# A fused attention kernel: value-bank splitting respaced, reciprocals broadcast by another engine, key loads earlier

**Profiler page.** The page is one execution under the profiler, slowest core; times in us unless marked ns, Lnnn a source line. Parts: engine busy times, 40 slices in busy tenths (PEclk is TensorE's granted clock), DMA queues, the critical chain, the costliest instruction groups (busy, mean ns, idle before and its releaser), DMA issues.

```text
span 219.5 us, 5635 instructions
## 1 busy us (share of the span) xinstructions
PE 201.3 (92%) x2335; PEld 159.2 (73%) x2335; DVE 144.1 (66%) x261; ACT 144.3 (66%) x245; POOL 122.6 (56%) x98
## 2 busy tenths in 40 slices
PE   6879999999998986999999999989898977799993
PEld 6645557777776754877778859874695877799992
DVE  2689886866859584545888751658658867676512
ACT  2488788898977882765477796764744999281200
POOL 1129898799999999587744995072352144000000
PEclk9999999999999999999999999999999999999998
DMA  6993998999999999999779991897910007241001
GB/s 183 333 409 113 176 214 147 235 146 249 211 206 231 240 215 191 225 170 208 149 78 387 378 362 19 331 375 232 344 57 0 3 9 269 115 129 65 3 0 48
DMA packets 68601, 40.91 MB, mean 186 GB/s; under 512 B 54664, under 2 KB 64608, under 8 KB 68448
## 3 DMA queue, kind: packets, MB, share of 16 engines
q1 hardware_dynamic: 68576, 40.56, 73.3%
HBM read 26.66 MB, written 0.26 MB: 123 GB/s over the span
## 4 chain that ended last, share of the span: by engine, by line
PE 71%; DVE 12%; DMA 6%; ACT 4%; issue 3%; SPq 2%; POOL 1%; ACTq 0%
PE ps L639 18%; PE ps L604 16%; PE ps L753 7%; PE ps L791 6%; PE ps L692 5%; PE ps L541 5%; PE ps L707 4%; DMA region_t<-region 4%; DMA region_a<-in_L_xattn_Wq_dram 3%; DVE nmax L1282 3%; DVE region_v L1118 2%; PE ps L660 2%; PE ps L671 2%; PE ps L700 1%; DVE region_x L1118 1%
## 5 line engine op out<-in xcount | busy, mean ns | idle before, releaser
L1282 DVE TENSOR_REDUCE nmax<-ps 128x1 f32<-128x1024 f32 x32 | 39.1, 1221 | 20.1 <-PE ps L604 20.1
L639 PE MATMUL ps<-region_t,region_c 128*128 128x128 f16 x768 | 47.6, 219 | 3.3 <-DMA region_t<-region 1.9
L639 PEld LDWEIGHTS ps<-region_t,region_c 128*128 128x128 f16 x768 | 45.0, 98 | 7.2 <-DMA region_t<-region 3.2
L604 PE MATMUL ps<-region_x,region_q 128*128 128x512 f16 x192 | 46.5, 379 | 0.4 <-DVE region_q L1118 0.2
L459 POOL TENSOR_TENSOR region<-region_p,region 128x1024 f16<-128x1024 f32 x19 | 40.6, 2143 | 9.1 <-ACT region L955 8.8
L970 ACT ACTIVATE region_p<-ps,nbias 128x1024 f32<-128x1024 f32 x32 | 35.8, 1119 | 14.3 <-DVE nbias L1284 14.2
L604 PEld LDWEIGHTS ps<-region_x,region_q 128*128 128x128 f16 x192 | 17.3, 98 | 17.7 <-issue 1.3
L1120 DVE TENSOR_TENSOR region_t<-ps,region_t 128x512 f16<-128x512 f32 x34 | 22.1, 686 | 7.6 <-ACT region_t L916 4.7
L955 ACT CAST region<-region_p 128x1024 f16<-128x1024 f32 x18 | 18.8, 1046 | 5.2 <-DMA region_t<-region 4.0
L916 ACT CAST region_t<-ps 128x512 f16<-128x512 f32 x26 | 13.9, 587 | 6.4 <-PE ps L541 6.4
L541 PEld LDWEIGHTS ps<-ident,region_p 128*128 128x128 f32 x104 | 12.0, 140 | 2.4
(11 more groups left out here) (206 smaller groups left out, 377.2 us busy)
## 6 DMA issues: line engine op xcount, KB each, us to landing
region<-in_L_ffn_w_dram SPq DMA_DIRECT2D x4, 1024.0 KB, 9.6
region_k<-in_L_ffn_w_dram SPq DMA_DIRECT2D x4, 1024.0 KB, 9.1
region_q<-in_L_ffn_w_dram SPq DMA_DIRECT2D x4, 1024.0 KB, 10.5
region_c<-in_L_ffn_w_dram SPq DMA_DIRECT2D x4, 1024.0 KB, 5.2
ctx_in<-in_ctx_dram SPq DMA_DIRECT2D x4, 512.0 KB, 5.6
region_k<-in_L_attn_v_dram SPq DMA_DIRECT2D x1, 2048.0 KB, 12.6
region<-in_L_attn_k_dram SPq DMA_DIRECT2D x4, 512.0 KB, 5.3
region_a<-in_L_xattn_Wq_dram SPq DMA_DIRECT2D x2, 512.0 KB, 5.4
```

The lines of the kernel that those rows point to most:

```text
L604: mm = pe.matmul(score_ps(g)[:, half * BANK:(half + 1) * BANK], qt[:, qw, b, 2 * t:2 * t + 2, :], ctxT[:, b % 2, cw, half * BANK:(half + 1 ...
L639: mm = pe.matmul(bank(1, PV)[:, q * P:(q + 1) * P], ctx_sb[:, b, cw, c], pT[:, g % TURNED, pw, c, :], start=(c == 0 and cw + pw == 0), sto ...
L1282: dve.tensor_reduce(nmax[:, g:g + 1], score_ps(g), AX.X, ALU.max, negate=True).then_inc(nmax_ok, 1)
```

**Timings so far.**

| | us |
|---|---|
| median of 3 runs (lowest, highest) | 220.4 (220.26, 220.78) |
| profiled execution | 221.22 |
| its span in the profile | 219.5 |
| busy in the span: TensorE | 201.3 (92%) |
| VectorE | 144.1 (66%) |
| ScalarE | 144.3 (66%) |
| GpSimd | 122.6 (56%) |

**Task.**

```python
def xattn(q, kv, Wq, Wk, Wv, Wo, bo):        # 16 heads of 64
    qh, kh, vh = heads(q @ Wq), heads(kv @ Wk), heads(kv @ Wv)
    attn = softmax(einsum('bhnd,bhmd->bhnm', qh, kh) * 64 ** -0.5)
    return merge(einsum('bhnm,bhmd->bhnd', attn, vh)) @ Wo + bo

def bank(q, k, v):                            # k, v: 2048 x 256
    scores = einsum('btd,nd->btn', q, k)
    gated = gelu(scores / norm(scores, axis=-1) * sqrt(2048))
    return einsum('btn,no->bto', gated, v)

# x: (4, 64, 256); ctx_512: (4, 1024, 128); all float32
x = x + xattn(layernorm(x), ctx_512, Wq, Wk, Wv, Wo, bo)
x = x + bank(layernorm(x), bank_k, bank_v)
x = x + ffn(layernorm(x), router_w, w1, b1, w2, b2)   # 8 experts, each takes its top 17 tokens of a batch
```

**Patch.** The 12 operations on the bank's values, before at every second tile from 3 to 25, go to tiles 3, 4, 6, 7, 10, 13, 16, 17, 19, 22, 25 and 26. The reciprocals of groups 0 to 4 are formed one tile later, and their spreading over 64 columns is done by ScalarE (`widen`) and no longer by VectorE, for all eight groups; TensorE's transposes of groups 0 to 3 move one tile later too. The four loads of the bank's keys move from tiles 5, 8, 11 and 16 to tiles 0, 2, 8 and 11.

```diff
--- before.py
+++ after.py
@@ -222,7 +222,7 @@
         scored = sem("scored")
         maxed = sem("maxed")
         exped = sem("exped")
-        recip = sem("recip")
+        recip, widened = sem("recip"), sem("widened")
         misc_ps = sem("misc_ps")
         misc_act = sem("misc_act")
         pv_ps = sem("pv_ps")
@@ -276,7 +276,7 @@
         pe_tiles = [g for g in range(TILES) if g not in dma_tiles]
         STEPS = TILES + 2
         ctx_at = {9: 2, 18: 3}
-        k_load_at = {5: 0, 8: 1, 11: 2, 16: 3}
+        k_load_at = {0: 0, 2: 1, 8: 2, 11: 3}
         k_at = {12: 0, 15: 1, 21: 2, 24: 3}
         POOL_HI = 1
         staged_items = []
@@ -288,7 +288,7 @@
             return item_no[key] % STAGES
         def turned_count(key):
             return 16 * (item_no[key] // STAGES + 1)
-        v_ops = {3 + 2 * n: n for n in range(12)}
+        v_ops = {3: 0, 4: 1, 6: 2, 7: 3, 10: 4, 13: 5, 16: 6, 17: 7, 19: 8, 22: 9, 25: 10, 26: 11}
         def place(h):
             m, r = divmod(h, 2)
             return 2 * (4 * (m // 4) + 2 * (m // 2 % 2) + r) + m % 2
@@ -296,8 +296,8 @@
             return SETUP + 2 * pe_tiles.index(g)
         EH = E // 2
         qk_banks = [bank(0, 2), bank(0, 3)] + 2 * [bank(1, TURN0), bank(1, TURN1)] + [bank(1, PV), bank(1, MISC)]
-        spread_at = {6: 0, 10: 1, 14: 2, 18: 3, 26: 4, 28: 5, 30: 6}
-        recip_at = {5: 0, 9: 1, 13: 2, 17: 3, 21: 4, 27: 5, 29: 6, 33: 7}
+        spread_at = {7: 0, 11: 1, 15: 2, 19: 3, 26: 4, 28: 5, 30: 6}
+        recip_at = {6: 0, 10: 1, 14: 2, 18: 3, 22: 4, 27: 5, 29: 6, 33: 7}
         def per_expert(row):
             return row.rearrange("p (e a) -> p e a", a=1).to_broadcast([P, EH, SEQ])
         def per_token(row):
@@ -610,7 +610,7 @@
                 turn_pair(first_unit(g), [[probs[:, g % 3, c * P:(c + 1) * P] for c in range(4 * half, 4 * half + 4)]
                                          for half in range(2)])
             def spread_recip(k):
-                pe.wait_ge(recip, k + 1)
+                pe.wait_ge(widened, k + 1)
                 if k == 0:
                     pe.wait_ge(small_ok, 1)
                 else:
@@ -948,6 +948,9 @@
                 b, half = divmod(k, 2)
                 act.wait_ge(misc_ps, k + 1)
                 act.copy(rb[half][:, :, b % 2, :], bank(1, MISC, 4 * SEQ).rearrange("p (m s) -> p m s", m=4)).then_inc(misc_act, 1)
+            def widen(k):
+                act.wait_ge(recip, k + 1)
+                act.copy(rden_wide, rden[:, GT * k:GT * k + GT].rearrange("p (q a) -> p q a", a=1).to_broadcast([P, GT, HD])).then_inc(widened, 1)
             def staged_hi(key, src):
                 n = item_no[key]
                 if n >= STAGES:
@@ -980,6 +983,8 @@
                     staged_hi(("p", g), probs[:, g % 3])
                 if g in spread_at:
                     recip_copy(spread_at[g])
+                if g in recip_at:
+                    widen(recip_at[g])
                 if g in ctx_at:
                     context_hi(ctx_at[g])
                 if g in k_at:
@@ -1299,10 +1304,7 @@
                 if g in recip_at:
                     k = recip_at[g]
                     dve.wait_ge(exped, GT * k + GT)
-                    link(dve.reciprocal(rden[:, GT * k:GT * k + GT], den[:, GT * k:GT * k + GT]))
-                    if k:
-                        dve.wait_ge(misc_ps, k)
-                    dve.tensor_copy(rden_wide, rden[:, GT * k:GT * k + GT].rearrange("p (q a) -> p q a", a=1).to_broadcast([P, GT, HD])).then_inc(recip, 1)
+                    dve.reciprocal(rden[:, GT * k:GT * k + GT], den[:, GT * k:GT * k + GT]).then_inc(recip, 1)
                 if g >= 2 and g - 2 not in dma_tiles:
                     q = g - 2
                     if q >= TURNED:
```

**Predicted.** The prediction took TensorE as nearly always busy in tiles 10 to 26, so its idle waits count: 220.4 - 3.0 (waits removed) + 2.9 (waits for ScalarE) - 1.0 (repaid) = 219.3 us, between 217.5 and 221.0.

**After the run.** New time over old: 1.0105, so slower.

| | before | changed |
|---|---|---|
| median (lowest to highest), us | 220.59 (220.26 to 221.33), 4 runs | 222.91 (222.83 to 223.35), 4 runs |
| profiled execution, us | 221.22 | 223.35 |
| its span, us | 219.5 | 221.6 |

The changed kernel is slower: ratio 1.0105, 95% interval 1.0067 to 1.0142, or 2.3 us. The forecast was 219.3 us, between 217.5 and 221.0.

What follows compares the result with a forecast made beforehand.

Steps and rivals of the forecast that it cites:

- TensorE's three waits of 0.73, 0.66 and 1.89 us: Tiles 10 to 26: two waits for VectorE's attended-value copy, one for a turned probability tile; 3.0 of 3.28 us off.
- TensorE now waits for ScalarE: ScalarE widens reciprocals only after the previous tile's exponential and cast; TensorE's waits, mainly groups 0, 2, 3, 5, add 2.9 us.
- 1.0 us is repaid: Waits early in the stretch let GpSimd and the DMA catch up, taking 1.0 us off.
- The value operation at tile 26: It stands before the GpSimd power that tile 27's normalisation needs; expected to be hidden, no time added.
- The strongest way to the other side: Turned-tile wait stays, nothing repaid, all ScalarE waits stand: 220.4 - 1.4 + 2.9 = 221.9 us; slower given 0.24.

**Why the prediction was wrong.**

The forecast was 219.3 us, 1.1 us faster; measured were 222.9 us, 2.3 us slower. The main causes are two additions to TensorE's path. ScalarE's spreading of the reciprocals costs about 2 us: with that alone given back to VectorE the changed kernel went from 222.9 to 221.0 us. The twelfth value operation at tile 26 costs about 1 us: with that one edit made in the kernel before, the time rose from 220.6 to 221.8 us. With both taken back the kernel took 219.6 us, where the kernel before took 220.2, so all the rest of the change gives 0.8 us by the ratio. In shares of the time before, a path through these kernels is -0.4 for the rest of the change, +0.5 for the operation, +0.95 for the spreading. That these add up to the measured 1.05% proves nothing, as they are differences of one chain. The check is that the single costs agree in other surroundings: the operation costs 0.33% with the spreading on ScalarE, 0.48% with it on VectorE and 0.54% in the kernel before; the spreading costs 0.95% with the operation at tile 26 and 1.10% without. The traces agree too. This is the time on TensorE from the scores of tile 5 (28.74 us in the kernel before) to the attention step of tile 17, the one that waited 1.89 us, and from there to the bank layer:

| kernel | first stretch, us | second stretch, us |
|---|---|---|
| before | 58.88 | 37.42 |
| before, twelfth operation at tile 26 | 58.36 | 39.01 |
| changed | 59.52 | 39.29 |
| changed, last two value operations one tile earlier | 59.21 | 37.93 |
| changed, spreading on VectorE | 56.93 | 39.08 |
| changed, both | 56.58 | 37.42 |

The operation costs 1.4 to 1.7 us in the second stretch, the spreading 2.6 us in the first and 0.2 to 0.5 in the second. That is more than the medians show, as both profiled runs with the spreading on VectorE were faster than the medians of their kernels (220.41 against 220.97 us, 218.67 against 219.58). With both taken back the second stretch has its length of before again.

Point by point:

- *TensorE's three waits of 0.73, 0.66 and 1.89 us shrink by 3.0 us.* The waits went, down to 0.25 us, but that was no gain of the same size. With the spreading given back to VectorE, 0.49 and 0.56 us of them were back, 1.05 in all: with the new waits for ScalarE, TensorE came to those places later, and the data was there by then.
- *TensorE now waits for ScalarE: about 1 us at groups 0 and 2, half of it at groups 3 and 5, nothing to speak of elsewhere, 2.9 us.* The mechanism was right and the sum nearly so: 1.03 and 1.14 us at groups 0 and 2, 0.40 at group 5, 0.62 at group 1 where little was expected, none that the trace names at group 3; 3.19 in all. It cost 1.9 us of time.
- *1.0 us is repaid, as GpSimd and the DMA catch up.* This is the step that failed first. The catching up is part of why the waits of before went away, so the same time was in part taken off twice. The prediction takes off 3.0 + 1.0 = 4.0 us. Measured on TensorE's path, half of that is there: both stretches together grew by 2.5 us, while the waits for ScalarE (3.19) and the loss near 117 us (1.35) make 4.5, which leaves 2.0 us gained. Without the waits for ScalarE and the twelfth operation at tile 26 the rest of the change gave 0.8 us of time.
- *The value operation at tile 26 delays the GpSimd power for tile 27, but that is hidden.* It was named and given no price, and it is the second cause. VectorE waits for the power in program order, 3.50 us in place of 0.47, with the maxima of tiles 28 and 29 behind it. In the kernel before, the tokens' low part ended at 114.21 and TensorE's transpose for group 6 began at 115.23, a slack of 1.02 us; the copy that the next attention step needs ended at 114.81 and the step began at 115.45, a slack of 0.64. The operation takes 2.13 us. An estimate from these rows, made after the result, is therefore 1.1 to 1.5 us, and it needed only the trace of before; near 117 us the changed kernel lost 1.35.
- *The strongest way to the other side, 221.9 us.* It had the waits on ScalarE at full price and nothing repaid, and still fell 1.0 us short: it, too, had the operation at tile 26 at nothing.

Left open: the span of the profiled run with both costs taken back is 2.6 us shorter than that of the profiled run of before, while the medians differ by 0.65 us. The profiled runs are not typical ones: that of before took 221.22 us, 0.6 above its median, the other 218.67, 0.9 below. The wait of 1.89 us is itself such a quantity. The kernel before with the twelfth operation at tile 26, which is the same up to tile 24, had 1.37 us there. Of the ten runs with both taken back, nine took 218.57 to 220.21 us and one 222.08; the kernel before took 219.81 to 220.43 on that chip. With the spreading alone on VectorE it was 219.69 to 222.30, against 220.10 to 221.37. What makes them vary was not tried, nor were the key loads, the later reciprocals and the other value operations told apart.

**What to carry to other kernels.**

When a change both removes waits of the busiest engine and adds earlier ones, do not take off the removed ones at full price, and do not count a repayment on top: here 4.0 us were taken off and 2.0 were there, as the added waits hid part of the removed ones. A side task has to be priced by what stands behind it on its own engine: follow that result until it meets the busiest engine, subtract the slack there, and give no "hidden" without a number. Handing a small copy to an engine with free time puts it behind that engine's queue; here the wait for 0.4 us of work was up to 1.14 us, because an exponential and a cast came first on ScalarE.

**What the runs showed of the hardware.**

A VectorE instruction with operands in SBUF can stand still beside a GpSimd instruction: the normalisation of 128x256 took 0.41 to 0.47 us alone and 2.35 us when a GpSimd subtraction of 2.13 us had started 0.07 us earlier. The spreading copy of 128x256 took 0.29 to 1.00 us on VectorE and 0.39 to 0.43 us on ScalarE:

```profile
L1305 DVE COPY xn<-rden x8: 294/786/998, 32.2 to 123.3; 128x256 f32<-128x256 f32 x8
```

```profile
L953 ACT COPY xn<-rden x8: 392/398/433, 36.0 to 126.6; 128x256 f32<-128x256 f32 x8
```

The first row is of the kernel before, the second of the changed one; columns: least, median and greatest duration in ns, then first and last start. Five of the eight copies on VectorE were long (0.57 to 1.00 us) and ended 0.14 to 0.15 us after a GpSimd instruction that ran when they started. In the changed kernel with the spreading on VectorE one took 1.92 us, beside a GpSimd subtraction of 2.13 us that had started 0.36 us earlier. Not every GpSimd instruction does this: in that same kernel another copy took 0.29 us within a multiplication (L466) of 2.92 us. A copy of 0.95 us in the kernel before, at 66.94, lies within such a multiplication too; what held it up no run shows. An order of instructions that avoids a wait for a GpSimd result can therefore lose the same time to the neighbour that now runs beside it, and the trace shows it as a long instruction and not as an idle engine.
